# Last retention slots, roots and router products in another order, and no filler products behind the strips

**Trace summary.** The page is one execution under the profiler, slowest core; times in us unless marked ns, Lnnn a source line. Parts: engine busy times, 40 slices in busy tenths (PEclk is TensorE's granted clock), DMA queues, the critical chain, the costliest instruction groups (busy, mean ns, idle before and its releaser), DMA issues.

```text
span 112.5 us, 3474 instructions; the slowest of 8 cores (109.4 to 112.5 us)
## 1 busy us (share of the span) xinstructions
PE 87.6 (78%) x1300; PEld 61.5 (55%) x1300; DVE 84.8 (75%) x354; ACT 65.0 (58%) x148; POOL 50.3 (45%) x85
## 2 busy tenths in 40 slices
PE   1913999995976987979999989797578976789900
PEld 0301276774854443668888878684355544457700
DVE  4040067899799637998799999999777999786990
ACT  5003668543666761323031336869998999699960
POOL 1020340069989986576540785985783015000000
PEclk9995579999999599999999999999999999999997
DMA  2999992132222291000000000000000000000146
GB/s 56 155 191 209 366 419 84 37 89 58 58 67 64 57 292 47 0 0 3 6 3 6 0 6 0 0 6 0 3 6 0 6 0 0 0 0 6 45 142 186
DMA packets 6289, 7.52 MB, mean 67 GB/s; under 512 B 514, under 2 KB 5506, under 8 KB 6018
## 3 DMA queue, kind: packets, MB, share of 16 engines
q1 hardware_dynamic: 6128, 6.94, 22.2%
q10 hardware_dynamic: 146, 0.37, 1.3%
HBM read 5.21 MB, written 2.10 MB: 65 GB/s over the span
## 4 chain that ended last, share of the span: by engine, by line
DVE 32%; PE 28%; ACT 11%; POOL 9%; issue 8%; DMA 8%; DVEq 1%; SPq 1%; POOLq 0%
DMA xin<-in_x_dram 8%; DVE terms L877 5%; PE pa L1102 5%; DVE reached_all L1007 4%; ACT xn L656 4%; PE pa L1223 3%; DVE hstat L841 3%; ACT hid L667 2%; PE banks L1162 2%; DVE part L995 2%; DVE hnorm L1071 2%; PE banks L1332 2%; DVE taps L816 2%; ACT xT L626 2%; PE banks L1091 2%
## 5 line engine op out<-in xcount | busy, mean ns | idle before, releaser
L636 ACT ACTIVATE V<-pa,scales 128x256 f32<-128x256 f32 x8 | 3.8, 474 | 20.7 <-DVE terms L877 20.7
L877 DVE TENSOR_TENSOR terms<-pa,trig 128x512 f32<-128x512 f32 x16 | 10.3, 684 | 1.3 <-PE pa L1223 1.0
L1091 PE MATMUL banks<-ones_b 128*128 128x512 bf16 x24 | 8.9, 504 | 2.3 <-DVE units L705 2.3
L538 POOL TENSOR_TENSOR qk<-terms 128x256 f32<-128x256 f32 x8 | 5.8, 728 | 9.8 <-DVE terms L877 9.8
L1321 PE MATMUL banks<-late,hid 128*64 128x64 f32 x256 | 9.7, 226 | 0.0
L1102 PE MATMUL pa<-xin,early 128*128 128x512 f32 x8 | 6.0, 869 | 4.3 <-DMA xin<-in_x_dram 4.3
L1321 PEld LDWEIGHTS banks<-late,hid 128*64 128x64 f32 x256 | 8.3, 137 | 1.7 <-issue 1.6
L677 ACT ACTIVATE hsq<-X,st 128x64 f32<-128x64 f32 x24 | 8.6, 434 | 0.0
L486 POOL TENSOR_TENSOR st<-st,half 128x5 f32<-128x5 f32 (+1 forms) x7 | 8.0, 1150 | 0.5 <-DVE st L844 0.4
L1223 PE MATMUL pa<-wproj_pair,xT 128*128 128x192 f16 x64 | 6.6, 246 | 1.8 <-ACT V L636 1.7
L656 ACT ACTIVATE xn<-X,st 128x64 f32<-128x64 f32 x20 | 7.1, 433 | 0.9 <-POOL st L517 0.9
(11 more groups left out here) (194 smaller groups left out, 231.7 us busy)
## 6 DMA issues: line engine op xcount, KB each, us to landing
trig<-in_position_tables_dram SPq DMA_DIRECT2D x2, 1024.0 KB, 13.5
X<-h_scratch SPq DMA_DIRECT2D x4, 256.0 KB, 4.0
h_scratch<-hrow SPq DMA_DIRECT2D x12, 80.0 KB, 2.1
late<-in_late_dram SPq DMA_DIRECT2D x1, 601.5 KB, 11.1
xin<-in_x_dram SPq DMA_DIRECT2D x2, 272.0 KB, 8.5
xin<-in_x_dram SPq DMA_DIRECT2D x2, 256.0 KB, 8.5
out_dram<-hnorm SPq DMA_DIRECT2D x4, 128.0 KB
out_dram<-hnorm SPq DMA_DIRECT2D x2, 256.0 KB
```

Source lines behind the costliest of these rows:

```text
L877: nc.vector.tensor_tensor(terms[:, 2 * ring:2 * ring + 2, :].rearrange("p t (g n) -> p t g n", g=4)[:, :, 2 * u:2 * u + 2, :], src.unsquee ...
L1091: mm(ps[:, 0, :], ones_b[:, :], ones_b[:, :].unsqueeze(1).broadcast_to([128, 4, 128]), start=True, stop=True)
```

**Timings so far.**

| what | value |
|---|---|
| time, median of 3 | 113.37 us (113.24 to 114.12) |
| the profiled execution | 114.33 us, its span on the slowest core 112.5 us |
| span of the cores | 109.4 to 112.5 us |
| PE, DVE, ACT, POOL busy | 78%, 75%, 58%, 45% of the span |
| the chain that ended last | DVE 32%, PE 28%, ACT 11%, POOL 9% |
| mean granted clock of the cores | 0.937 to 0.984 |

**Task.**

```python
h = tok(x)                                  # 1x1 conv, BN, relu, 3x3 dynamic taps: 4096 tokens of 64
h = concatenate([cls_tok, h])               # 4097 tokens
h = h + retention(layernorm(h), W_Q, W_K, W_V)
#   Q, K rotated by position; out[n] = sum_m (Q[n].K[m]) * gamma**(n-m) * V[m], m <= n
h = h + ffn(layernorm(h))
#   weights = t @ wr + br                   # router, one number a token
#   idx = top_k(weights, 2048)[:2047]       # which tokens are processed
#   y = (gelu(t[idx] @ w1 + b1) @ w2 + b2) * weights[idx]
#   out = t with y added at idx
```

**Change tried.**

- TensorE: no fillers behind the strips (`WARM_DRAIN`) or in the first two slots (`WARM_FIRST`). The last slot's score stands a step sooner, its state product and output behind the first hidden product. Each count comes one product sooner.
- VectorE: the last slots' masks and sums come first, and three slots' router products behind all statistics. The second variance is computed in two pieces. Slots 5, 6 and 7 are scaled in rounds 1, 3 and 5.
- GpSimd: the roots are taken for slots 0-1, 2, 3-4, 5-6 and 7. Each low part has a place of its own, five of them behind a question (`s_asked`). The base of slot 1 comes at k=8.
- ScalarE: norms of slots 5 to 7 go one step later; it also makes the base of slot 0.

```diff
 FFN_LAG = NSLOT + 1
-BASED = 2
+ACT_NORMS = 5
...
-    return {5: [(0, 2)], 7: [(2, 4)], 9: [(4, 6), (6, 8)]}.get(k, [])
+    return {5: [(0, 2)], 6: [(2, 3)], 7: [(3, 5)], 9: [(5, 7), (7, 8)]}.get(k, [])
...
-def based_at(k):
-    return {7: [(0, 0)], 12: [(1, 4)]}.get(k, [])
+def high_at(k):
+    return [s for s in range(NSLOT) if k == s + (6 if s < ACT_NORMS else 7)]
+def low_at(k):
+    return {7: [(0, 0)], 8: [(1, 0), (2, 0)], 11: [(3, 1)], 12: [(4, 3)], 13: [(5, 5), (6, 5)], 14: [(7, 7)]}.get(k, [])
...
-    return range(k - FFN_LAG, k - FFN_LAG + 1) if BASED <= k - FFN_LAG < NSLOT else range(0)
+    return range(k - FFN_LAG, k - FFN_LAG + 1) if 2 <= k - FFN_LAG < NSLOT else range(0)
...
         s_grown, s_base_act = sem("base_scales_ready"), sem("base_ready_on_scalar")
+        s_first_grown = sem("first_base_scales_ready")
         s_wmean, s_wproj = sem("weight_means_done"), sem("centred_weights_ready")
...
-        WARM_START, WARM_DRAIN, WARM_FIRST = 9, (3, 4, 1, 1, 0), (4, 2)
-        POOL_SCALES, ACT_NORMS = 5, 5
-        LOW_ON_VECTOR, ASKS = 4, 1
+        WARM_START, WARM_DRAIN, WARM_FIRST = 9, (0, 0, 0, 0, 0), (0, 0)
+        POOL_SCALES = 5
         STEPS = NSLOT + FFN_LAG + 1
-        FIRST_COUNT, PER_COUNT = 9, 2
+        FIRST_COUNT, PER_COUNT = 8, 2
...
                 pool.wait_ge(n2["high"], s + 1)
-                if s > LOW_ON_VECTOR:
-                    pool.wait_ge(n2["parts"], LOW_ON_VECTOR + 1)
                 nc.gpsimd.tensor_tensor(xparts[:, slot(s), 1, :], xn[:, slot(s), :], xparts[:, slot(s), 0, :],
...
             for k in range(STEPS):
-                for s, questions in based_at(k):
-                    after(pool, s_asked, ASKS * questions)
-                    pool.wait_ge(n2["normed"], s + 1)
-                    nc.gpsimd.tensor_tensor(base[:, slot(s), :], X[:, slot(s), :], xn[:, slot(s), :], ALU.add).then_inc(s_base, 1)
                 if k < NSLOT:
...
                                             ALU.subtract).then_inc(s_wsplit, 1)
+                if k in (7, 8):
+                    for s, _ in low_at(k):
+                        low_part(s)
+                if k == 8:
+                    nc.gpsimd.tensor_tensor(base[:, slot(1), :], X[:, slot(1), :], xn[:, slot(1), :], ALU.add).then_inc(s_base, 1)
                 for first, end in rooted_at(k):
-                    if end == NSLOT:
-                        low_part(3)
                     cs, n = slice(PER * first, PER * end), end - first
                     pool.wait_ge(n2["stats"], end)
-                    if end < NSLOT:
+                    if end <= ACT_NORMS:
                         nc.gpsimd.tensor_scalar(st2[:, 1, cs], xstat[:, cs, 2], 1.0 / D, EPS,
...
                     else:
-                        pool.wait_ge(s_last_variance, 1)
+                        pool.wait_ge(s_last_variance, end - NSLOT + 2)
                     nc.gpsimd.tensor_tensor(st2[:, 2, cs], st2[:, 1, cs], half[:, 0:PER * n], ALU.pow).then_inc(n2["rstd"], n)
-                    if end < NSLOT:
+                    if end <= ACT_NORMS:
                         shift(first, end)
-                if k == 10:
-                    shift(NSLOT - 2, NSLOT)
-                    cs = slice(PER * BASED, NCH)
+                    if first == 0:
+                        nc.gpsimd.tensor_scalar(st2[:, 3, slot(0)], st2[:, 2, slot(0)], 1.0, None, ALU.add).then_inc(s_first_grown, 1)
+                if k > 8:
+                    for s, questions in low_at(k):
+                        pool.wait_ge(s_asked, questions)
+                        low_part(s)
+                if k == 11:
+                    shift(ACT_NORMS, NSLOT)
+                    cs = slice(2 * PER, NCH)
                     nc.gpsimd.tensor_scalar(st2[:, 3, cs], st2[:, 2, cs], 1.0, None, ALU.add).then_inc(s_grown, 1)
-                for s in normed_at(k):
-                    if s not in (3, LOW_ON_VECTOR):
-                        low_part(s)
...
                     last.then_inc(s_setup, 1)
-                for s in normed_at(k):
+                for s in high_at(k):
                     if s < ACT_NORMS:
...
                     nc.scalar.activation(xparts[:, slot(s), 0, :], xn[:, slot(s), :], ACT.Copy).then_inc(n2["high"], 1)
+                if k == 6:
+                    act.wait_ge(s_first_grown, 1)
+                    for n in range(PER):
+                        last = nc.scalar.activation(base[:, n, :], X[:, n, :], ACT.Identity, scale=st2[:, 3, n:n + 1],
+                                                    bias=st2[:, 0, n:n + 1])
+                    last.then_inc(s_base_act, 1)
                 if 0 <= k - FFN_LAG < NSLOT:
...
                 last.then_inc(n2["stats"], 1)
-                if s == NSLOT - 1:
-                    cs = slice(PER * (NSLOT - 2), NCH)
-                    dve.wait_ge(n2["stats"], NSLOT)
+                if s >= NSLOT - 2:
+                    cs = slice(PER * ACT_NORMS, PER * s + PER) if s < NSLOT - 1 else slot(s)
+                    dve.wait_ge(n2["stats"], s + 1)
                     nc.vector.tensor_scalar(st2[:, 1, cs], xstat[:, cs, 2], 1.0 / D, EPS,
...
-            for k in range(NSLOT + 3):
-                if k < NSLOT:
-                    rotate(k)
+            for k in range(NSLOT):
+                rotate(k)
                 if k == 0:
...
                     class_token(5)
-                if 0 <= k - 1 < NSLOT:
+                if 0 <= k - 1:
                     states(k - 1)
-                if 0 <= k - 3 < NSLOT:
+                if 0 <= k - 3:
                     add_residual(k - 3)
                     stats2(k - 3)
-                    weigh(k - 3)
-            scale_row(ACT_NORMS)
-            low = slot(LOW_ON_VECTOR)
-            dve.wait_ge(n2["high"], LOW_ON_VECTOR + 1)
-            dve.wait_ge(n2["parts"], LOW_ON_VECTOR)
-            nc.vector.tensor_tensor(xparts[:, low, 1, :], xn[:, low, :], xparts[:, low, 0, :], ALU.subtract).then_inc(n2["parts"], 1)
+                    if k < NSLOT - 1:
+                        weigh(k - 3)
+            mask_scores(NSLOT - 2)
+            weigh(NSLOT - 4)
+            states(NSLOT - 1)
+            add_residual(NSLOT - 3)
+            mask_scores(NSLOT - 1)
+            stats2(NSLOT - 3)
+            for s in (NSLOT - 2, NSLOT - 1):
+                add_residual(s)
+                stats2(s)
+            for s in range(NSLOT - 3, NSLOT):
+                weigh(s)
...
                 prepare(n)
-                if n < 2:
-                    scale_row(NSLOT - 2 + n)
+                if n in (1, 3):
+                    scale_row(ACT_NORMS + n // 2)
                 if n == 2:
...
                 prepare(n)
+                if n == 5:
+                    scale_row(NSLOT - 1)
...
                     dve.wait_ge(s_scaled, end - ON_SCALAR)
-                dve.wait_ge(s_base, min(end, BASED))
-                after(dve, s_base_act, end - BASED)
+                if first < 2 <= end:
+                    dve.wait_ge(s_base, 1)
+                dve.wait_ge(s_base_act, max(end - 1, 1))
                 nc.vector.tensor_tensor(yraw[:, cs, :], yraw[:, cs, :], base[:, cs, :], ALU.add).then_inc(s_fin, 1)
...
                     project(k)
-                if 0 <= k - 2 < NSLOT:
+                if 0 <= k - 2 < NSLOT - 1:
                     score(k - 2)
-                if 0 <= k - 3 < NSLOT:
+                if 0 <= k - 3 < NSLOT - 1:
                     from_state(k - 3)
...
                     class_token(k)
-                if 0 <= k - 3 < NSLOT:
+                if 0 <= k - 3 < NSLOT - 1:
                     output(k - 3)
+                if k == NSLOT:
+                    score(NSLOT - 1)
                 if 0 <= k - FFN_LAG < NSLOT:
...
                         take_turns()
+                        if k == FFN_LAG and h == 0:
+                            from_state(NSLOT - 1)
+                            output(NSLOT - 1)
                 for s in turned_at(k):
```

**Forecast.** One chain was to bound the slowest core: last strips and copies, first projection, slots, last root, router key, rounds, finals. Fillers +0.7, start of rounds −1.7 and rounds +0.6 gave −0.4 us: 112.8 us, range 111.3 to 114.3.

**After the run.** The edit cost 2.3% of the run time.

The changed kernel takes 116.47 us (median of four, 116.26 to 117.72) against 113.67 us (113.24 to 114.12) of the kernel before, timed with it: the ratio is 1.0229, with a 95% interval of 1.0182 to 1.0276. It is slower by more than 1%. In some executions one die of the chip runs longer at a lower granted clock; every ratio in this text leaves these out, the medians in microseconds of the experiments do not. The profiled execution took 116.26 us; its cores' spans are 112.2 to 114.5 us (before 109.4 to 112.5), and their mean granted clock is 0.895 to 0.925 (before 0.937 to 0.984).

The account below looks back on a forecast made before the run.

Parts of the forecast that it names:

- The fillers: First projections on TensorE: without fillers the second and perhaps third run at the lower clock, plus 0.6 us each, in sum plus 0.7.
- The fillers behind the strips: They run while ScalarE still copies strips (1.78 us in one piece), so removing them brings almost nothing; they keep TensorE busy.
- The start of the rounds: Last slot to first count: reordered output and stats and a smaller last root start the key about 1.7 us earlier; minus 1.7.
- The last root: Before the router key: four columns instead of eight, estimated at 1.1 us where eight took 1.67 us.
- The rounds: Selection rounds: base addition and two low parts leave, minus 0.9; question-released low parts and three row scalings, plus 1.5; net plus 0.6.
- the way to a slower kernel that was named: Lower clock through four or five slots, 0.6 us each, with low parts in every round: 114.6 us; slower by over 1%: 0.21.

**Why the prediction was wrong.**

The prediction was 112.8 us, with no more than 114.3; the kernel took 116.47 us, 2.3% over the kernel before.

**The main cause.** Two things took the gain away. Slot 5's low part (the rest that its high fp16 part leaves) is made on GpSimd and was released by question 5, while TensorE has to get past the transposes that read it before it can count the answer to question 5; and the filler products that kept TensorE at full clock into the first slots were gone. With the fillers alone put back the ratio to the kernel before fell from 1.0229 to 1.0040, with only the release moved to question 4 it fell to 1.0022, with both it was 0.9866. These last three kernels ran on one chip, at 114.82, 114.88 and 112.95 us: each of the two faults costs 1.9 us where the other is mended. So both together turn a gain of 1.3% into a loss of 2.3%.

**What bounds the kernel** was named rightly as one chain of last strips, slots, last root, rounds and finals, with one thing left out: in the rounds it also passes through GpSimd's low parts.

**The fillers** were put at plus 0.7 us: the right mechanism, the term too small. It gave 0.6 us to each of two or three projections and still came to 0.7 in sum. The first two projections took 1.46 and 1.44 us on all cores, where before they took 0.82 but for the first of two cores (1.44); the third took 1.25 to 1.46 us on six of the eight, and the stretch from the first projection to the first masked scores went from 8.53 to 9.85 us, plus 1.32. On the two cores whose third projection took 0.83 us it was 9.78 us, so nearly all of it came from the first two. The kernel before with nothing but its fillers removed became slower by 0.82% (0.45 to 1.19%), 0.9 us. The Trainium skill's page "TensorE: Matmul & The Clock Gate", section "Part 1: The HAM clock gate (the "warmup" mystery)", says that the default state is throttled and activity releases the throttle. The trace agrees: with the release moved and only the six fillers of the first two slots put back, the third projection took 0.82 us on all eight cores; the second, behind the first four of them, did so on three and took 0.99 to 1.49 us on five.

**The fillers behind the strips** were put at almost nothing as dead work. The first projection did start 0.44 us earlier when the kernel before lost its fillers, 0.35 us earlier in the changed kernel (medians of the cores, whose starts spread over 2 to 3 us). That they also keep the clock up was said, but not priced by itself: with those behind the strips left out and those of the slots kept, every core ran its first projection at the lower clock, and the stretch was 9.49 us in place of 8.52.

**The start of the rounds** was put at minus 1.7 us, and the total was 1.63, but not in the way forecast. The key was to start 1.7 us earlier. The first question came 1.25 us earlier: from the first masked scores to the last slot's sum it was 1.19 us less, and from there to the question only 0.06. The last root did shrink as estimated, from 1.67 us to 1.01 to 1.04 for four columns, but the key then waited for VectorE's own router products, which now stand behind all statistics: on the slowest core the roots ended at 82.36 us and the products at 82.95. The other 0.38 us came from the count that stands one product sooner, 1.40 us behind the question in place of 1.78. That the sum fits is in part luck.

**The rounds** were put at plus 0.6 us, and here the prediction missed most. From the first question to the weights the stretch grew by 2.04 us although the earlier first count took off 0.38, so 2.42 us stand against the 0.6. The failed step is that of the low parts: they were priced by what they do to VectorE beside them, and not by who waits for them. TensorE works in order. The transposes of slot 5 stand ahead of the fifth count, they wait for slot 5's low part, and that was held until the fifth question. TensorE stood still for 2.15 us, the last 0.80 of them with the question asked, and the count began 1.86 us behind the question's end; with the release moved to question 4 it began 0.05 us behind it. The gap of the two counts was then 3.19 us in place of 4.49; by an estimate from the rows it would be about 0.5 less, but a row scaling beside the low part now took 0.93 us in place of 0.42.

**The clock in the rounds** is the smaller part of that loss. In the changed kernel the granted clock fell to 0.50 for 98 to 100 us on the slowest core, and a count took 0.62 us in place of 0.42. The wait alone does not explain it: with the fillers back the same wait stood on all eight cores, and five of them kept the full clock; their stretch from the fifth count to the weights was 9.15 us in place of 9.66, so the low clock is worth 0.5 us. Why it falls on one core and not on another stays open.

What was left with both mended, from the first question to the weights, was 20.25 us (7.67 + 3.19 + 9.39) against 19.76 of the kernel before. With the 0.38 us this is 0.87 us for row scalings and low parts in the rounds, so the part that was priced, plus 0.6, was of the right size; no run takes the scalings and the low parts out one by one. In all the medians of the stretches grew by 1.90 us and the slowest core's span by 2.0, while the ratio stands for 2.6: the last 0.6 us no trace places. The range's upper end left no room for a wait between engines that the new order makes; the way to a slower kernel that was named, a lower clock through four or five slots, went on for two or three.

**What to carry to other kernels.**

When an operation is held back by a semaphore so that it does not disturb another engine, look for everything that stands behind its reader on each in-order engine. Here an operation that had to be done ahead of the answer to question 5 was released by question 5, TensorE stood still for 2.15 us, and moving the release by one question was worth 1.87 us. Before filler products are removed, read the granted clock of the stretch behind them, not the idleness of the path that they sit on: here fifteen of them in two places held the first three projections at 0.82 us on nearly every core. And when several changes come together, take each one back alone: the rest of this one was worth 1.3%.

**What the runs showed of the hardware that was not expected.**

The lower clock can fall on work behind a wait. On core 2 of the changed kernel TensorE waited 2.15 us, until 95.68 us; the granted clock was 1.00 up to 97 us, 0.72 in the next us and 0.50 from 98 to 100 us, when TensorE was busy again, and a pair of products of 0.60 us took 1.03 us. But the wait does not decide it: with the fillers put back the same wait was followed by the low clock on three cores of eight, and with slot 5's low part released in time and only one set of fillers there, three cores of sixteen had the low clock in the rounds with no wait longer than 0.96 us from the fourth count on.

The gap between the fourth and the fifth count was 4.48 to 5.07 us on all eight cores of the profiled execution, and 3.19 or 3.20 on all eight with the earlier release. GpSimd's low part of 0.67 us beside VectorE cost a small operation 0.45 us (0.68 in place of 0.23) and a row scaling 0.51 us (0.93 in place of 0.42). Of the two sets of fillers neither alone held the gain: the ratios were 1.0049 with those in the slots and 1.0068 with those behind the strips, on one chip, and 0.9866 with both, on another.
